# A four-layer graph block: group norms of the recurrent stage put off by a group, x turned by fp32 transposes in the attention, and unread products in the attention's first tiles

## What was changed

In the recurrent layer the sum goes straight into x, and group g's statistics and scaling are issued between the steps of group g+1 (k = 5, 7, 9, ... 19); the last group's norms stay where they were. The third and fourth output unit take banks 4 and 5, the first two stage-0 units after them wait for the unit four back. The first group's body is taken out of the loop. In the attention GpSimd copies x instead of splitting it, TensorE turns the copy by four fp32 transposes per batch instead of eight fp32r products with the identity, and in tiles 0 to 5 three unread products are issued; the unread products write bank `O + 1` instead of `O`. The parts left out below are the own-rows flag in `Norm`, `unit_bank` in the two functions that empty the banks, and the same unrolling of the first body on ScalarE and TensorE.

```diff
...
@@ -114,12 +115,13 @@
         self.summed, self.counted, self.averaged = c("summed"), c("counted"), c("averaged")
         self.eps_added, self.rooted, self.normed = c("eps_added"), c("rooted"), c("normed")
 
-    def dve_stats(self, dve, g, n):
+    def dve_stats(self, dve, g, n, rows=None):
 
         k = n % self.slots
+        rows = rows or (lambda c: self.sum[:, k, c, :])
         wait(dve, self.summed, g, n)
         for c in range(C):
-            last = dve.bn_stats(self.stats[:, k, c, :], self.sum[:, k, c, :])
+            last = dve.bn_stats(self.stats[:, k, c, :], rows(c))
         last.then_inc(self.counted.sem, 1)
         wait_apart(dve, self.counted, g, n)
         for c in range(C):
@@ -139,12 +141,13 @@
         pool.tensor_tensor(self.rstd[:, k, :], self.var_eps[:, k, :], self.power[:],
                            ALU.pow).then_inc(self.rooted.sem, 1)
 
-    def dve_apply(self, dve, g, n, out):
+    def dve_apply(self, dve, g, n, out, rows=None):
 
         k = n % self.slots
+        rows = rows or (lambda c: self.sum[:, k, c, :])
         wait(dve, self.rooted, g, n)
         for c in range(C):
-            last = dve.tensor_scalar(out(c), self.sum[:, k, c, :], self.mean_var[:, k, c, 0:1],
+            last = dve.tensor_scalar(out(c), rows(c), self.mean_var[:, k, c, 0:1],
                                      self.rstd[:, k, c:c + 1], ALU.subtract, ALU.mult)
         last.then_inc(self.normed.sem, 1)
 
@@ -653,6 +656,8 @@
         assert GATES % RING == 0 and K == 22
         UNITS_AT = {0: 0, 8: 1, 10: 2, 12: 3, 14: 4, 16: 5, 18: 6, 20: 7}
         TAIL = ((8,), (9,), (10,), (11,))
+        STATS_AT = {5: 0, 9: 1, 13: 2, 17: 3}
+        APPLY_AT = {k + 2: b for k, b in STATS_AT.items()}
         OUT_STAGE = 3 * GB
 
         def split(pool, g, ahead):
@@ -664,13 +669,21 @@
                 wait_apart(pool, x_hi, g, b + GB * ahead)
                 pool.tensor_tensor(x_s[:, 1, b], src, f(x_s[:, 0, b]), ALU.subtract).then_inc(x_lo.sem, 1)
 
+        def unit_bank(n):
+
+            stage, b = n // GB % 4, n % GB
+            return ps[:, RING - 2 + b % 2] if stage == 3 and b >= 2 else ps[:, RING + n % 2]
+
         def unit(pe, g, n):
 
             stage, b = n // GB % 4, n % GB
-            bank = ps[:, RING + n % 2]
+            bank = unit_bank(n)
             if stage == 0:
                 wait(pe, x_lo, g, n // (4 * GB) * GB + b)
-            wait(pe, conv_lo, g, n - 2)
+            if stage == 3 and b >= 2 or stage == 0 and b < 2 and n >= 4 * GB:
+                wait(pe, conv_lo, g, n - 4)
+            else:
+                wait(pe, conv_lo, g, n - 2)
             if stage == 0:
                 for c in range(C):
                     last = products(pe, bank, [x_s[:, h, b, c] for h in range(2)],
...
@@ -842,7 +855,7 @@
         fc = sb("d_fc", [P, 2, N])
         tc = sb("d_tc", [P, 2, N])
         h2 = sb("d_h2", [P, 2, N])
-        norm = Norm(nc, ctx, "ln1", GB, aside)
+        norm = Norm(nc, ctx, "ln1", GB, aside, own_rows=False)
         gate_ready, gate_tanh = count("d_gate_ready", GATES), count("d_gate_tanh", GATES)
         LATER = sum(1 for t in LSTM if t[1])
         ig_done, fc_done = count("d_ig_done", LATER), count("d_fc_done", LATER)
@@ -858,9 +871,11 @@
                 for b in range(GB):
                     norm.pool_root(pool, g, b)
 
-            with pool.Fori(0, NG - 1) as g:
+            split(pool, 0, 1)
+            with pool.Fori(1, NG - 1) as g:
                 split(pool, g, 1)
-                roots(g)
+                roots(g - 1)
+            roots(NG - 2)
             roots(NG - 1)
 
         @block.scalar
...
@@ -909,6 +925,9 @@
         def _(dve):
             credit(dve, ig_done, fc_done, state_done, h2_done, h2_hi, h2_lo)
             norm.start_dve(dve)
+
+            def rows_of(g, b):
+                return lambda c: x[:, bass.ds(g * GB + b, 1), c].rearrange("p a d -> p (a d)")
 
             def output(g, k):
 
@@ -926,7 +945,13 @@
                 wait(dve, h2_hi, g, k)
                 dve.tensor_tensor(lo, flat(h2[:, k % 2], k), f(hi), ALU.subtract).then_inc(h2_lo.sem, 1)
 
-            def body(g, ahead):
+            def stats(g, b):
+                norm.dve_stats(dve, g, b, rows_of(g, b))
+
+            def apply(g, b):
+                norm.dve_apply(dve, g, b, rows_of(g, b), rows_of(g, b))
+
+            def body(g, ahead, behind):
                 for b in range(GB):
                     unit_lo(dve, g, OUT_STAGE + b)
                 for k in range(K):
@@ -937,6 +962,10 @@
                         output(g, k - 1)
                     if ahead and k in UNITS_AT:
                         unit_lo(dve, g, 4 * GB + UNITS_AT[k])
+                    if behind and k in STATS_AT:
+                        stats(g - 1, STATS_AT[k])
+                    if behind and k in APPLY_AT:
+                        apply(g - 1, APPLY_AT[k])
                     wait(dve, gate_tanh, g, gate_number(k, "g"))
                     target = ig[:, k % 2, 0:w] if s else state[:, k % 2, 0:w]
                     ins = dve.scalar_tensor_tensor(target, gk[:, 0, 0:w], 1.0, gk[:, 2, 0:w], ALU.add, ALU.mult)
@@ -956,21 +985,20 @@
                 for b in range(GB + 1):
                     if b < GB:
                         wait(dve, turned, g, b)
-                        wait(dve, norm.normed, g, b - 2)
-                        dve.scalar_tensor_tensor(norm.sum[:, b % 2].rearrange("p c d -> p (c d)"), ps[:, b], 0.5,
-                                                 x[:, bass.ds(g * GB + b, 1)].rearrange("p a c d -> p (a c d)"),
-                                                 ALU.mult, ALU.add).then_inc(norm.summed.sem, 1)
-                        norm.dve_stats(dve, g, b)
+                        rows = x[:, bass.ds(g * GB + b, 1)].rearrange("p a c d -> p (a c d)")
+                        dve.scalar_tensor_tensor(rows, ps[:, b], 0.5, rows, ALU.mult, ALU.add).then_inc(norm.summed.sem, 1)
                         if ahead:
                             for u in TAIL[b]:
                                 unit_lo(dve, g, 4 * GB + u)
-                    if b >= 1:
-                        norm.dve_apply(dve, g, b - 1,
-                                       lambda c: x[:, bass.ds(g * GB + (b - 1), 1), c].rearrange("p a d -> p (a d)"))
-
-            with dve.Fori(0, NG - 1) as g:
-                body(g, True)
-            body(NG - 1, False)
+                        else:
+                            stats(g, b)
+                    if b >= 1 and not ahead:
+                        apply(g, b - 1)
+
+            body(0, True, False)
+            with dve.Fori(1, NG - 1) as g:
+                body(g, True, True)
+            body(NG - 1, False, True)
 
         @block.tensor
         def _(pe):
...
@@ -1525,7 +1554,7 @@
         aside = sem("t_aside")
         count = lambda n, per: Count(sem("t_" + n), per, aside)
         ident_r = sb("t_ident_r", [P, P], F32R)
-        x_s = sb("t_x_split", [P, BODY, 2, C, D], F32R)
+        x_c = sb("t_x_copy", [P, BODY, C, D])
         xt_s = sb("t_xt_split", [P, BODY, 2, N], F32R)
         qk = sb("t_qk", [P, BODY, 4, N], F32R)
         stack = sb("t_stack", [98, BODY, HEADS, 2, N], F32R)
@@ -1540,7 +1569,7 @@
         ps = ctx.enter_context(nc.psum_tensor("t_banks", [P, 8, N], F32))
         S, T, O, M, R = 0, 2, 4, 6, 7
 
-        x_hi, x_lo, xt_ready, xt_hi, xt_lo = (count(n, BODY) for n in ("x_hi", "x_lo", "xt_ready", "xt_hi", "xt_lo"))
+        x_in, xt_ready, xt_hi, xt_lo = (count(n, BODY) for n in ("x_in", "xt_ready", "xt_hi", "xt_lo"))
         qk_ready, qk_hi, qk_lo = (count(n, 2 * BODY) for n in ("qk_ready", "qk_hi", "qk_lo"))
         v_ready, v_done = (count(n, BODY) for n in ("v_ready", "v_done"))
         stacked = [count(f"stacked{m}", 16 * 3) for m in range(BHD)]
@@ -1611,22 +1640,19 @@
 
         @block.gpsimd
         def _(pool):
-            def split(g, n):
-                j, src = n % BODY, batch_of(g, n).rearrange("p a c d -> p (a c) d")
+            def rows_copy(g, n):
                 wait_apart(pool, xt_hi, g, n - BODY)
-                pool.tensor_copy(x_s[:, j, 0], src).then_inc(x_hi.sem, 1)
-                wait_apart(pool, x_hi, g, n)
-                pool.tensor_tensor(x_s[:, j, 1], src, f(x_s[:, j, 0]), ALU.subtract).then_inc(x_lo.sem, 1)
+                pool.tensor_copy(x_c[:, n % BODY], batch_of(g, n).rearrange("p a c d -> p (a c) d")).then_inc(x_in.sem, 1)
 
             def start():
-                credit(pool, x_hi, x_lo, norm.summed)
+                credit(pool, x_in, norm.summed)
                 norm.start_pool(pool)
-                split(0, 0)
-                wait_apart(pool, x_lo, 0, 0)
+                rows_copy(0, 0)
+                rows_copy(0, 1)
+                wait_apart(pool, x_in, 0, 1)
                 pool.memset(f(stack[96:98, :, :, 1]), -1.0).then_inc(filled, 1)
                 pool.wait_ge(filled, 2)
-                split(0, 1)
-                split(0, 2)
```

(24 more changed lines are left out.)

## The program it belongs to

```python
x = _layernorm(x + _L0_gnn_ref(...))   # 8 Euler steps of a diffusion over adj
x = _layernorm(x + _L1_gnn_ref(...))   # two graph convolutions, then four dilated LSTMs
x = _layernorm(x + _L2_gnn_ref(...))   # attention along 256 edges
x = _layernorm(x + _L3_gnn_ref(...))   # masked self-attention
...
# _L1_gnn_ref
h = jax.nn.relu(jnp.einsum('ts,bsh->bth', adj, x @ Wg0 + bg0))
h = jax.nn.relu(jnp.einsum('ts,bsh->bth', adj, h @ Wg1 + bg1))
for p in range(1, MAX_SKIP + 1):       # windows of p nodes, last state of each
    nw = Tv // p
    wins = h[:, :nw * p, :].reshape(Bv * nw, p, Hd)
    last = _lstm_last(Wih[p - 1], Whh[p - 1], bih[p - 1], bhh[p - 1], wins)
    idx = jnp.arange(nw) * p + (p - 1)
    h = h.at[:, idx, :].set(last.reshape(Bv, nw, Hd))
...
# _L3_gnn_ref, 4 heads of 32
scores = jnp.einsum('bhid,bhjd->bhij', q, k) / np.sqrt(HEAD_DIM) + mask
attn = jax.nn.softmax(scores, axis=-1)
out = jnp.einsum('bhij,bhjd->bhid', attn, v)
```

## The kernel as it stood

| what | us |
|---|---|
| median of three runs (1535.54 to 1541.92) | 1537.21 |
| the profiled execution, its own time / span of its trace | 1536.52 / 1534.7 |
| mean granted TensorE clock of the execution | 0.921 |
| first recurrent group: steps end, turning begins (trace, us from the start) | 527 |
| second recurrent group's first gate product | 561.5 |
| last norm of the recurrent stage ends | 879.7 |
| first tile of the attention's main loop | 1074.0 |
| norm of one batch on VectorE: statistics, aggregation, scaling (4 instructions each) | 0.87, 0.38, 1.11 |
| GpSimd on one batch of x in the attention: cast, subtraction | 0.61, 1.28 |

### Its profile

One profiled execution on the slowest core, in us unless ns is written; L12 is line 12 of the kernel. 1 busy time (PEld: TensorE's weight loads), 2 busy tenths in 40 slices (PEclk: granted clock), 3 DMA queues, 4 the chain that ended last, 5 costly groups with the idle time before them and its releaser, 6 DMA issues. The chain is left out here.

```text
span 1534.7 us, 25595 instructions
## 1 busy us (share of the span) xinstructions
PE 1368.3 (89%) x7903; PEld 1218.0 (79%) x7903; DVE 892.8 (58%) x2585; ACT 725.1 (47%) x1335; POOL 287.6 (19%) x334
## 2 busy tenths in 40 slices
PE   5799999997779979979988649588999999999997
PEld 3688888896658958968967648575899999999997
DVE  5713433434456676676676673694336666666664
ACT  2211111020245545545556314322547888888885
POOL 0044243312110020030010133254011111112011
PEclk9999999999699989989999769869559999999998
DMA  6011000000100000000000020003112323332320
GB/s 176 0 28 29 7 21 9 18 0 15 73 1 1 1 0 0 0 0 0 0 0 1 4 102 1 1 0 80 35 31 69 73 69 68 71 72 62 73 49 21
DMA packets 39353, 48.44 MB, mean 32 GB/s; under 512 B 5494, under 2 KB 23420, under 8 KB 39036
## 3 DMA queue, kind: packets, MB, share of 16 engines
q1 hardware_dynamic: 39292, 47.69, 12.3%
HBM read 18.31 MB, written 4.19 MB: 15 GB/s over the span
## 5 line engine op out<-in xcount | busy, mean ns | idle before, releaser
L1835 PEld LDWEIGHTS t_banks<-t_v,t_prob 128*128 128x128 f32 x2048 | 289.9, 205 | 24.1
L1835 PE MATMUL t_banks<-t_v,t_prob 128*128 128x66 f32 x2048 | 275.8, 281 | 0.0
L1721 DVE CUSTOM_DVE_ANT_0 t_masked<-t_banks,t_mask 128x512 f32<-128x512 f32 x256 | 176.0, 689 | 116.8 <-PE t_banks L1805 116.0
L876 ACT ACTIVATE d_gates<-d_banks,d_gate_bias 128x256 f32<-128x256 f32 (+2 forms) x312 | 158.9, 566 | 27.9 <-PE d_banks L98 24.0
L1650 ACT ACTIVATE t_prob<-t_banks 128x512 f32<-128x512 f32 x256 | 152.8, 597 | 39.5 <-PE t_banks L1822 36.0
L1655 ACT COPY t_banks<-t_mask_t 128x512 f32<-128x512 f32 x256 | 151.1, 590 | 9.2 <-PE t_banks L1880 1.1
L96 PE MATMUL d_banks<-d_h_split,d_wih_split 128*128 128x256 f32 (+2 forms) x312 | 105.8, 339 | 23.2 <-DVE d_h_split L927 18.5
L1822 PE MATMUL t_banks<-t_stack 98*128 98x512 f32 x256 | 124.2, 485 | 1.6 <-ACT t_stack L1682 1.1
L134 POOL TENSOR_SCALAR ln_var_eps<-ln_mean_var 128x4 f32<-128x4 f32 x48 | 12.9, 268 | 510.4 <-DVE ln_mean_var L126 510.4
L1805 PE MATMUL t_banks<-t_stack 96*128 96x512 f32 x256 | 107.1, 420 | 0.4 <-DVE t_low L1721 0.4
L98 PE MATMUL d_banks<-d_h_split,d_wih_split 128*128 128x256 f32 (+2 forms) x312 | 103.7, 332 | 0.0
(11 more groups left out here) (352 smaller groups left out, 3402.9 us busy)
## 6 DMA issues: line engine op xcount, KB each, us to landing
t_stack<-t_qk SPq DMA_DIRECT2D x192, 128.0 KB, 2.4
x_all<-in_x SPq DMA_DIRECT2D x16, 256.0 KB, 5.5
xt<-in_xT SPq DMA_DIRECT2D x16, 256.0 KB, 2.6
out<-x_all SPq DMA_DIRECT2D x16, 256.0 KB, 2.3
s_adjt<-in_adjT SPq DMA_DIRECT2D x1, 1024.0 KB, 6.0
s_adj<-in_adj SPq DMA_DIRECT2D x1, 1024.0 KB, 8.3
d_at<-in_adjT SPq DMA_DIRECT2D x1, 1024.0 KB, 5.4
d_wih<-in_WihT SPq DMA_DIRECT2D x1, 1024.0 KB, 5.1
```

The source lines that it names most:

```text
L876: act.activation(gates[:, k % 2, GATE[gate], 0:columns(k)], ps[:, n % RING, 0:columns(k)], ACT.Tanh, bias=gate_b[:, p - 1, GATE[gate]:GATE ...
L1721: dve.tensor_tensor_reduce(masked[:, t % 2], ps[:, S + t % 2], mask[:, c], 1.0, -BIG, ALU.add, ALU.min, low[:, m % 4, c:c + 1]).then_inc(m ...
L1835: last = pe.matmul(ps[:, O + m % 2, 2 * q * (DH + 1):2 * (q + 1) * (DH + 1)], prob[:, m % 4, c, q * P:(q + 1) * P], v_w[:, j, c, two:two + ...
```

## Forecast, written ahead of the run

The prediction took VectorE to bound the kernel at the three boundaries between recurrent groups, with TensorE waiting. It summed 1537 - 18 (recurrent stage) - 30 (attention's clock) - 2 (transposes and freed GpSimd time) = 1487 us, range 1474 to 1522.

## Timing with the edit

| what | before | after |
|---|---|---|
| median of eight runs, us | 1537.82 (1535.53 to 1541.92) | 1487.06 (1485.87 to 1492.68) |
| span of the profiled execution, us | 1534.7 | 1485.0 |
| mean granted clock | 0.921 | 0.948 |

The account below looks back on a forecast made before the run.

Parts of the forecast that it names:

- The clock: Start of the attention: 70 us at clock 0.50 would be 38 at full pace; 32 us to be had, 30 counted.
- The 6 in 10: Start of the attention: the chance given that the unread products fill the gaps before the clock's drop and gain the time.
- The boundaries: Between groups of the recurrent stage: each boundary loses some 9 us of its 15; three make 27 us.
- The price of the put-off norms: Steps of the recurrent stage: twelve batches' statistics and scaling take 28 us, a third of it charged, 9 us.
- The credit: Recurrent stage: norms put off and two more banks together gain 27 us at the boundaries, net 18 us.
- The transposes: Attention: eight products take 1.08 us, four transposes about 0.85; with the freed GpSimd time, 2 us counted.
- The slower side: Recurrent steps: all 28 us of norms on the chain, unread products at half clock for 8 us: 1546 us; slower 0.03.

## Looking back

### Why the prediction hit the total, and which of its steps missed

The main cause of the measured 50.8 us is TensorE's clock in the first 32 tiles of the attention. In the kernel before it stood at 0.50 (the 1.2 GHz level) for 70 us with TensorE busy 69.97 of them; now it is 1.00 (2.4 GHz) from the first tile, and those tiles take 51.7 us in place of 88.1. The unread products do it: put alone into the kernel before, they brought 1537.5 us down to 1502.48, with the same 32 tiles at 52.8 us. In the changed kernel they are worth less: without them it took 1502.75 us, 15.7 more, 11.6 of them in these tiles, since the clock then stayed at 0.50 for 27.3 us in the profile and not for 78.5 as before the change.

- **The clock, step right.** The forecast took 32 us from the pace at either level (290 products in 70 us, 307 in 40), less 2 for the unread products. Measured 36.3 us, of which 1.0 is the transposes: some 35. The low stretch was longer than the 70 us I counted (78.5), and the unread products cost next to nothing (26.41 us for tiles 0 to 15 with them, 26.34 for a steady batch), as they fill idle time: TensorE was idle 2.34 of the 6 us from the first tile on before the change, and 0.05 of 6 after it. The 6 in 10 rested on the reading that idle time before the fall of the clock caused it: TensorE was busy 13.01 us of the last 18 before it. Filling it held the clock in all three profiled kernels that had the products.
- **What brings the clock back.** The Trainium skill (TensorE: Matmul & The Clock Gate, Part 1, "What's actually happening") has the clock released by recent activity and lowered by the lack of it. For the fall the trace agrees; for the rise busy time alone did not suffice here, as the 69.97 of 70 us at 0.50 show.
- **The boundaries, a term mis-sized.** The forecast took 9 of the some 15 us between the start of the scaling and the next group's first gate product at one boundary, times three: 27 us. (It named the two rows of times as its source; these give 34.5 us, from turning to gate.) By this measure the first two boundaries gained 8.8 and 7.5 us, the third 1.7. In the third GpSimd splits no x for a group to come: the eight scalings took 2.13 us before the change where they took 4.70 at the first, TensorE's gaps were 1.81 and 2.24 us, and the clock was at 0.50 for 3.4 us, not 10.2. One boundary was read and multiplied. The opening of the first group, which the extra banks also shorten, gave 3.3 us that the sum lacked. The scaling at the third boundary (timeline of the kernel before):

```profile
778.75 2.13 DVE L147 TENSOR_SCALAR x_all<-ln_sum,ln_mean_var,ln_rstd 128x128 f32 x8
```

- **The price of the put-off norms, a term mis-sized.** The forecast charged a third of their 28 us, 9 us, with VectorE idle for part of the steps. The steps grew by 16.5 us. With these norms left out of the changed kernel the steps fell by 13.3 us and the whole by 14.9. Free time on VectorE did not help, because the norms stand ahead of a state's update, for which its tanh and then the next step wait: of the 16.5 us, TensorE spent 12.0 idle (34.5 against 22.5 in all steps). The other 4.5 us it was busy longer for as many products; the mean clock was 0.98 in the third group's steps, where it had been 1.00, and 0.94 in the last's, where it had been 0.95. The norms themselves cost the last group most, 6.7 us against 3.6 and 3.1 in the two before it. Its steps have no units of a next group, and TensorE was idle 9.2 us in them already before the change, against 4.4 in each other group's. The last group's steps, first in the kernel before, then after (stretch, length, busy PE, PEld, DVE, ACT and POOL, then the granted clock, DMA share and GB/s):

```profile
787.52:861.63 74.11, 64.87 (x378) 58.43 (x378) 51.79 (x107) 48.49 (x99) 0.00 (x0) 0.95 0.00 1
```

```profile
775.46:856.07 80.61, 67.26 (x379) 59.78 (x379) 59.85 (x155) 48.20 (x99) 5.84 (x8) 0.94 0.00 1
```

- **The credit was given to the wrong part.** The forecast credited the norms' move and the two more banks together. With the two more banks alone and the norms left in place the recurrent stage gained 17.5 us; with the norms also put off it gains 4.8. The move, with the splitting that it carries into the steps, takes 4.9 us more off the boundaries and gives 17.6 back in the steps. Net recurrent: 18 us forecast, 4.8 measured here and 2.2 in the kernel before with the whole recurrent part put in alone. The two banks together with the attention's part, norms left at the boundaries, were not run; from these stretches it would take about 1474 us (an estimate: 1487.1 less 12.7).
- **The transposes, a term mis-sized.** The forecast was 0.85 us for four, from sixteen in the setup that started within 3.1 us. Those rows were read without their clock, which was 0.50 from 59 to 62 us. Four take 0.60 us at 1.00, where the eight products took 1.08, so 0.5 us a batch, and some 7 us in all (1.0 in the first 32 tiles, 5.5 behind them, 0.6 in the prologue), not 2. The kernel before with this part alone took 1506.2 us, 31.3 less, but most of that is the clock coming back after 27.3 us in place of 78.5 in its profile, not the transposes' own time. The window of the kernel before around the setup's transposes (the same columns), and a batch's four transposes in the kernel after:

```profile
59.00:62.00 3.00, 3.00 (x16) 3.00 (x16) 2.73 (x10) 1.59 (x3) 0.00 (x0) 0.50 0.00 0
```

```profile
1367.52 0.60 PE L1873 MATMUL t_banks<-ident,t_x_copy 128*128 128x128 f32 x4
```

The total of 1487 was hit because misses cancelled: the recurrent stage gave 13 us less than forecast, the attention some 10 more, and 2.6 us came outside both: 0.8 ahead of the recurrent stage's first output unit, and 1.8 between its last turning and the attention, where the last group's norms, now in place in x, ended 0.6 us sooner. The rest of it is not explained. The slower side had all 28 us of norms on the chain; by the run without them 13.3 us were.

### What to carry to other kernels

Before a fall of the clock is paid for, look for idle TensorE time just ahead of it and fill that with products nobody reads; here 18 were worth 35 us in the kernel before and 15.7 in the changed one, depending on how long the clock would have stayed down. Free time on an engine says nothing of the price of work put between the links of a recurrence: look at what waits right behind the place, and try the smaller half of a change (here two PSUM banks) by itself. Read a duration of TensorE together with its stretch's granted clock, and look at every repeat of a boundary before multiplying one.

### What the runs showed that was not expected

- The clock can stay at 0.50 while TensorE is never idle, and in all five profiles with a low stretch there (the kernel before, the recurrent part alone, the two banks alone, the transposes alone, the changed one without unread products) it came back 2.4 to 2.7 us behind the start of a batch's q product, three products of 512 columns. In two of them that was the q product laid into tiles 0 to 15 (27.3 us low), in three the one in tiles 16 to 31 (78.5 us low); in these three the first q product had passed without bringing the clock back, so that the q product does it is not shown. The lines from the changed kernel without unread products (timeline; products at 0.63 us before, 0.40 after):

```profile
1101.24 0.77 PE L96 MATMUL t_banks<-t_xt_split,t_w_split 128*128 128x512 f32 x1
...
1102.24 0.63 PE L98 MATMUL t_banks<-t_xt_split,t_w_split 128*128 128x512 f32 x1
...
1105.06 0.39 PE L1831 MATMUL t_banks<-t_stack 96*128 96x512 f32 x1
```

Why the short stretch came in the two profiles with transposes and the long one in the three without is open; the two kernels with transposes and a fall also had a run near 1550 us each, and the kernel before had two of 13 near 1516 us. The Trainium skill (TensorE: Matmul & The Clock Gate, Part 4: PE-mode transpose) says that transposes do not count as activity for the clock in the way other products do; no run here isolates that.
- GpSimd's splitting of x slows VectorE's casts and scalings beside it: 1.27 us for 0.29, 2.11 for 1.11. The Trainium skill (GPSIMD Engine Reference, section 1, Specifications) has GpSimd's SBUF interfaces shared with VectorE, with contention when VectorE's instruction is in a 2-port mode or reads two SBUF inputs. The slowing fits the sharing; in which mode these instructions ran no run here shows.
